# Layer 0 shared attention: key and value projections scaled in place in PSUM, value low parts on VectorE

**Trace summary.** The page is one execution under the profiler, slowest core; times in us unless marked ns, Lnnn a source line. Parts: engine busy times, 40 slices in busy tenths (PEclk is TensorE's granted clock), DMA queues, the critical chain, the costliest instruction groups (busy, mean ns, idle before and its releaser), DMA issues. The chain is left out here.

```text
span 5478.5 us, 110304 instructions
## 1 busy us (share of the span) xinstructions
PE 4705.0 (86%) x43448; PEld 3266.8 (60%) x43448; DVE 3166.7 (58%) x6640; ACT 2488.8 (45%) x5391; POOL 2329.8 (43%) x2354
## 2 busy tenths in 40 slices
PE   5788888795999997789979999659979999977898
PEld 3466666683566666655556666435546666667565
DVE  4667766345666664444456666646556666654444
ACT  2565655321566652254435556322225666511554
POOL 1466766300566660033326666323316666600332
PEclk8899999866999996699989999779989999966899
DMA  1433333001433330011033443111113334200110
GB/s 51 155 98 115 102 113 95 16 0 38 109 102 96 97 84 8 19 46 46 31 83 99 116 109 98 29 46 37 47 46 101 96 98 115 64 14 2 54 46 31
DMA packets 238296, 376.95 MB, mean 69 GB/s; under 512 B 87696, under 2 KB 154616, under 8 KB 237626
## 3 DMA queue, kind: packets, MB, share of 16 engines
q1 hardware_dynamic: 237888, 371.31, 23.8%
HBM read 208.73 MB, written 28.54 MB: 43 GB/s over the span
## 5 line engine op out<-in xcount | busy, mean ns | idle before, releaser
L1853 DVE TENSOR_REDUCE cross_top_parts<-cross_score_ps 128x1 f32<-128x512 f32 (+3 forms) x1536 | 844.5, 570 | 513.3 <-PE cross_score_ps L1577 510.9
L1553 POOL TENSOR_TENSOR cross_probs_low<-cross_probs 128x512 f16<-128x512 f32 (+1 forms) x768 | 657.5, 881 | 955.4 <-ACT cross_probs L1779 955.0
L1553 POOL TENSOR_TENSOR cross_probs_low<-x_norm_t 128x512 f16<-128x512 f32 (+1 forms) x768 | 659.1, 880 | 338.4 <-ACT x_norm_t L1779 338.0
L2215 PE MATMUL ffn_up_ps<-ffn_xnt_high,ffn_w_up_high 128*128 128x512 f16 x992 | 390.2, 393 | 150.1 <-POOL ffn_w_up_low L2172 83.9
L2318 DVE TENSOR_TENSOR ffn_hid_low<-ffn_hid_piece,ffn_hid_high 128x512 f16<-128x512 f32 (+1 forms) x384 | 384.9, 1009 | 198.8 <-ACT ffn_hid_piece L2270 99.4
L1592 PE MATMUL cross_weight_ps<-cross_q_parts,cross_k_rows 98*128 98x128 f16 (+3 forms) x4992 | 469.4, 225 | 34.0 <-issue 13.6
L1577 PE MATMUL cross_score_ps<-cross_k_rows,cross_q_parts 33*128 33x512 f16 (+3 forms) x1280 | 436.5, 347 | 30.7 <-DVE cross_top_parts L1853 16.3
L1592 PEld LDWEIGHTS cross_weight_ps<-cross_q_parts,cross_k_rows 98*128 98x128 f16 (+3 forms) x4992 | 343.9, 101 | 176.7 <-issue 107.7
L2233 PE MATMUL ffn_out_ps<-ffn_w_down_high,ffn_hid_high 128*128 128x256 f16 (+1 forms) x1536 | 419.7, 273 | 8.2 <-DVE ffn_hid_low L2318 8.2
L2233 PE MATMUL ffn_out_ps<-ffn_w_down_low,ffn_hid_high 128*128 128x256 f16 (+1 forms) x1536 | 418.4, 272 | 0.0
L2233 PE MATMUL ffn_out_ps<-ffn_w_down_high,ffn_hid_low 128*128 128x256 f16 (+1 forms) x1536 | 418.4, 272 | 0.0
(11 more groups left out here) (307 smaller groups left out, 11007.0 us busy)
## 6 DMA issues: line engine op xcount, KB each, us to landing
cross_k_rows<-cross_k_high SPq DMA_DIRECT2D x768, 100.1 KB, 2.2
cross_k_rows<-cross_k_low SPq DMA_DIRECT2D x384, 100.1 KB, 2.2
cross_ctx_high<-kept_ctx_high SPq DMA_DIRECT2D x45, 800.5 KB
cross_ctx_low<-kept_ctx_low SPq DMA_DIRECT2D x45, 800.5 KB
x_res<-in_ctx SPq DMA_DIRECT2D x48, 512.0 KB, 5.3
cross_ctx<-in_ctx_t SPq DMA_DIRECT2D x15, 1601.0 KB, 7.6
kept_ctx_high<-cross_ctx_high SPq DMA_DIRECT2D x16, 800.5 KB, 10.2
kept_ctx_low<-cross_ctx_low SPq DMA_DIRECT2D x16, 800.5 KB, 11.5
```

Source lines behind the costliest of these rows:

```text
L1553: pool.tensor_tensor(probs_low[u % 2][0:m, t0:t0 + k, :], probs[u % 2][0:m, t0:t0 + k, :], upper_half(m, u % 2, t0, t0 + k), ALU.subtract) ...
L1853: dve.tensor_reduce(top_parts[:, u % 2, n:n + 1], score_ps[n % 2][:, 0:w], AX.X, ALU.max).then_inc(part_found, 1)
L2215: mm = pe.matmul(bank[0:w, :], wp[:, c, part * hidden + a:part * hidden + a + w], xp[:, c, h * BANK:(h + 1) * BANK], start=(c == 0 and j = ...
```

**Timings so far.**

- median of 3 runs: 5487.01 us (5479.67 to 5492.6)
- the profiled execution's own time: 5480.31 us
- its span: 5478.5 us
- TensorE (PE) busy: 4705.0 us, 86%
- VectorE (DVE) busy: 3166.7 us, 58%
- ScalarE (ACT) busy: 2488.8 us, 45%
- GpSimd (POOL) busy: 2329.8 us, 43%
- mean granted TensorE clock: 0.889

**Computes.**

```python
c = layer_norm(ctx) * cln_g + cln_b          # (16, 1601, 256)
q = xn @ Wq                                  # 16 heads of 64
k, v = split(c @ Wkv)                        # (16, 1601, 64) each
o = softmax(q @ k.T * 64**-0.5) @ v          # (16, 16 heads, 64, 64)
x = x + o @ Wo
```

**Patch.** The scaling writes back into its own PSUM bank, and the tile `cut` is gone with the waits that guarded it. High and low parts of keys and values read the bank. The low parts of the values move from GpSimd to VectorE, behind the second score reduction of the unit, where the keys' are. The fill bank is chosen by the number of the group (alternating) and no longer by the slot (2u, always bank 0 in the loop), and is given back to TensorE when the low part is made, not after the scaling.

```diff
@@ -594,7 +594,6 @@
         v_parts = [s.sb(f"v_parts{i}", [P, KT, 2, dv + 1], F16) for i in range(2)]
 
         spare = core.xn[:, :, :].rearrange("p t f -> p (t f)")
-        cut = spare[:, 0:2 * BANK].rearrange("p (n f) -> p n f", n=2)
         mixed = spare[:, 2 * BANK:4 * BANK].rearrange("p (n u f) -> p n u f", n=2, u=UNITS)
         probs = [s.sb("probs", [P, KT, P]),
                  core.xnt[:, :, :].rearrange("p c t -> p (c t)")[:, 0:KT * P].rearrange("p (t q) -> p t q", q=P)]
@@ -650,16 +649,12 @@
             parts = [(P, t0, t0 + len(full))] if full else []
             return parts + ([(TAIL, KT - 1, KT)] if len(full) < k else [])
 
-        def cut_number(kind, n, nb):
-
-            return (NK + NV) * nb + n + (NK if kind == "v" else 0)
-
         def fill_free(eng, kind, n, nb):
 
             if kind == "k":
-                eng.wait_ge(k_cut, NK * nb + n + 1)
+                eng.wait_ge(k_split, NK * nb + n + 1)
             elif kind == "v":
-                eng.wait_ge(v_cut, NV * nb + n + 1)
+                eng.wait_ge(v_split, NV * nb + n + 1)
             else:
                 eng.wait_ge(rstd_copied, nb + 1)
 
@@ -774,17 +769,6 @@
                     pool.tensor_tensor(column_piece(ctx_low[q], n), column_piece(ctx, n), column_piece(ctx_high[q], n),
                                        ALU.subtract).then_inc(ctx_split, 1)
 
-                def values_low(n, nb, q):
-
-                    pool.wait_ge(v_high_done, NV * nb + n + 1)
-                    t0 = v_groups[n][0]
-                    for m, t1, t2 in key_rows(*v_groups[n]):
-                        piece = cut[0:m, cut_number("v", n, nb) % 2, (t1 - t0) * dv:(t2 - t0) * dv].rearrange(
-                            "p (t f) -> p t f", f=dv)
-                        done = pool.tensor_tensor(v_parts[q][0:m, t1:t2, 1, 0:dv], piece, v_parts[q][0:m, t1:t2, 0, 0:dv],
-                                                  ALU.subtract)
-                    done.then_inc(v_split, 1)
-
                 def make_low(b, u):
 
                     for g, (t0, k) in enumerate(key_groups):
@@ -795,8 +779,6 @@
 
                 for n in range(NCP):
                     context_low(n, 0, 0)
-                for n in range(NV):
-                    values_low(n, 0, 0)
                 for n in range(NCP):
                     context_low(n, 1, 1)
                 make_low(0, 0)
@@ -805,9 +787,6 @@
                     for u in range(UNITS):
                         if project or u + 1 < UNITS:
                             make_low(*after(b, u, 1))
-                        for slot in (2 * u, 2 * u + 1):
-                            if project and fills[slot] and fills[slot][0] == "v":
-                                values_low(fills[slot][1], b + 1, 1 - q)
                         if prepare:
                             for n in context_units[u]:
                                 context_low(n, b + 2, q)
@@ -971,7 +950,7 @@
                         if project and fills[2 * u]:
                             kind, n = fills[2 * u]
                             pe.wait_ge(ctx_split, NCP * (b + 1) + (DC * (n + 1) if kind == "k" else NCP))
-                            do_fill(kind, n, b + 1, 2 * u)
+                            do_fill(kind, n, b + 1, n)
                         if ahead:
                             weights(*after(b, u, 1), 2)
                         if ahead_3:
@@ -1019,18 +998,18 @@
 
                 def high_of_fill(kind, n, nb):
                     q = nb % 2
-                    at = cut_number(kind, n, nb) % 2
+                    bank = fill_ps[n % 2]
                     if kind == "k":
                         a, w = key_cols[n]
                         act.wait_ge(k_cut, NK * nb + n + 1)
-                        act.activation(k_rows[q][0:kd, a:a + w], cut[0:kd, at, 0:w], ACT.Identity,
+                        act.activation(k_rows[q][0:kd, a:a + w], bank[0:kd, 0:w], ACT.Identity,
                                        bias=k_bias[0:kd, :]).then_inc(k_high_done, 1)
                     else:
                         t0 = v_groups[n][0]
                         act.wait_ge(v_cut, NV * nb + n + 1)
                         for m, t1, t2 in key_rows(*v_groups[n]):
-                            done = act.activation(v_parts[q][0:m, t1:t2, 0, 0:dv], cut[
-                                0:m, at, (t1 - t0) * dv:(t2 - t0) * dv].rearrange("p (t f) -> p t f", f=dv), ACT.Copy)
+                            done = act.activation(v_parts[q][0:m, t1:t2, 0, 0:dv], bank[
+                                0:m, (t1 - t0) * dv:(t2 - t0) * dv].rearrange("p (t f) -> p t f", f=dv), ACT.Copy)
                         done.then_inc(v_high_done, 1)
 
                 def exps(b, u, g):
@@ -1161,39 +1140,42 @@
                     dve.tensor_reduce(top_cols[:, u % 2, :], top_parts[:, u % 2, :], AX.X, ALU.max,
                                       negate=True).then_inc(top_found, 1)
 
-                def cut_of_fill(kind, n, nb, bank):
+                def cut_of_fill(kind, n, nb):
                     q = nb % 2
-                    at = cut_number(kind, n, nb) % 2
+                    bank = fill_ps[n % 2]
                     if kind == "k":
                         a, w = key_cols[n]
                         dve.wait_ge(k_projected, NK * nb + n + 1)
                         if n == 0:
                             dve.wait_ge(rstd_in, 16 * (nb + 1))
-                            if nb:
-                                dve.wait_ge(v_split, NV * nb)
-                        elif n >= 2:
-                            dve.wait_ge(k_split, NK * nb + n - 1)
-                        dve.tensor_tensor(cut[0:kd, at, 0:w], bank[0:kd, 0:w], rstd_rows[:, a:a + w],
+                        dve.tensor_tensor(bank[0:kd, 0:w], bank[0:kd, 0:w], rstd_rows[:, a:a + w],
                                           ALU.mult).then_inc(k_cut, 1)
                     else:
                         t0 = v_groups[n][0]
                         dve.wait_ge(v_projected, NV * nb + n + 1)
-                        dve.wait_ge(k_split, NK * (nb + 1))
                         for m, t1, t2 in key_rows(*v_groups[n]):
-                            rows = slice((t1 - t0) * dv, (t2 - t0) * dv)
+                            piece = bank[0:m, (t1 - t0) * dv:(t2 - t0) * dv].rearrange("p (t f) -> p t f", f=dv)
                             done = dve.tensor_tensor(
-                                cut[0:m, at, rows].rearrange("p (t f) -> p t f", f=dv),
-                                bank[0:m, rows].rearrange("p (t f) -> p t f", f=dv),
-                                rstd_cols[q][0:m, t1:t2].unsqueeze(2).broadcast_to([m, t2 - t1, dv]), ALU.mult)
+                                piece, piece, rstd_cols[q][0:m, t1:t2].unsqueeze(2).broadcast_to([m, t2 - t1, dv]), ALU.mult)
                         done.then_inc(v_cut, 1)
 
-                def low_of_keys(n, nb):
+                def low_of_fill(kind, n, nb):
                     q = nb % 2
-                    a, w = key_cols[n]
-                    dve.wait_ge(k_high_done, NK * nb + n + 1)
-                    dve.scalar_tensor_tensor(out=k_rows[q][kd:2 * kd, a:a + w], in0=cut[0:kd, cut_number("k", n, nb) % 2, 0:w],
-                                             scalar=k_bias[0:kd, :], in1=k_rows[q][0:kd, a:a + w],
-                                             op0=ALU.add, op1=ALU.subtract).then_inc(k_split, 1)
+                    bank = fill_ps[n % 2]
+                    if kind == "k":
+                        a, w = key_cols[n]
+                        dve.wait_ge(k_high_done, NK * nb + n + 1)
+                        dve.scalar_tensor_tensor(out=k_rows[q][kd:2 * kd, a:a + w], in0=bank[0:kd, 0:w],
+                                                 scalar=k_bias[0:kd, :], in1=k_rows[q][0:kd, a:a + w],
+                                                 op0=ALU.add, op1=ALU.subtract).then_inc(k_split, 1)
+                    else:
+                        t0 = v_groups[n][0]
+                        dve.wait_ge(v_high_done, NV * nb + n + 1)
+                        for m, t1, t2 in key_rows(*v_groups[n]):
+                            piece = bank[0:m, (t1 - t0) * dv:(t2 - t0) * dv].rearrange("p (t f) -> p t f", f=dv)
+                            done = dve.tensor_tensor(v_parts[q][0:m, t1:t2, 1, 0:dv], piece, v_parts[q][0:m, t1:t2, 0, 0:dv],
+                                                     ALU.subtract)
+                        done.then_inc(v_split, 1)
 
                 def low_queries(n):
 
@@ -1250,10 +1232,9 @@
                 dve.tensor_tensor(w_low[:, :, :], w_gained[:, :, :], w_high[:, :, :], ALU.subtract).then_inc(w_split, 1)
                 for n in range(2, NQ):
                     low_queries(n)
-                for n, (kind, i) in enumerate(first_fills[1:]):
-                    cut_of_fill(kind, i, 0, fill_ps[n % 2])
-                    if kind == "k":
-                        low_of_keys(i, 0)
```

(9 more changed lines are left out.)

**Estimate beforehand.** Layer 0's batch loop was taken as bound by TensorE feeding VectorE with scores, a chain breaking once per batch. 102 - 5 - 20 = 77 us saved gave 5410 us, 8 times in 10 between 5360 and 5455.

**After the run.** Change in run time: -1.7%.

| | before | after |
|---|---|---|
| median | 5487.19 us (5479.67 to 5492.6, 4 runs) | 5391.45 us (5389.35 to 5393.81, 4 runs) |
| span of the profiled run | 5478.5 us | 5392.0 us |
| mean granted TensorE clock | 0.889 | 0.902 |

The ratio is 0.9827, 95% interval 0.981 to 0.9844: 95.7 us less. All of it comes from layer 0's attention. Its last weight product starts at 917.1 us instead of 1009.7, with the first at 205.8 us in both; the stages behind it kept their length within 7 us. In its loop the long instruction of the earlier trace rows came every 52.0 us (262.27 to 938.62, 13 batches); its successor comes every 45.7 us (259.63 to 853.13).

A forecast was written before the change was run, and what follows sets the result against it.

The forecast's parts named there:

- the end of the hold takes 6.8 us off each batch: Layer 0's loop, first key group's low part: 4.57 us waiting plus 2.25 us clock saved per batch, 102 us.
- the value low parts cost 5 us on VectorE: Layer 0: three value low parts per batch, at most 0.75 us each, where VectorE waits for fills; 5 us charged.
- part comes back as a wait for the third raw group: Layer 0's statistics: VectorE may wait up to 3.7 us per batch; TensorE charged 1.3 us per batch, 20 us.
- TensorE wouldn't wait for the fill banks: Layer 0's fill banks: released later but now alternating, so no TensorE wait on them expected; no charge.
- The way to the other side: Layer 0's key low part still held by GpSimd, value low parts add 35 us: 5522 us; slower given 0.03.

**Why the forecast held, and which terms of it were wrong.**

**The main cause: VectorE was shut out behind GpSimd once per batch, and TensorE lost its score banks and then its clock.** Before, the low part of the first key group read two SBUF operands and took 5.6 us in 14 of 15 batches, where 0.75 us is its own time; it ended 0.54 or 0.55 us after an unbroken run of GpSimd instructions. TensorE waited 4.57 us for a score bank, and then ran for 5.9 us at a granted clock of 0.50, its lower level. After, the same operation reads a PSUM bank and one SBUF operand and never takes more than 746 ns.

Three runs show the parts of this. With the keys alone scaled in PSUM and the values as before (the keys' half alone), the low part started in the middle of the same GpSimd run, with 5.08 us of it to go, and took 0.74 us: two operands in SBUF are a condition. With GpSimd's probability low parts halved and nothing of VectorE changed, the longest low part was 747 ns and the time 5372.15 us, in a single run: GpSimd's run is the other condition. And with the hold put back as reductions of PSUM (4.27 us, no part of GpSimd's) the changed kernel went from 5391.45 to 5448.99 us: the length of the hold costs the time.

In the whole change the long hold is removed twice over. The operand from PSUM ends it, and so does taking the value low parts off GpSimd: with only that half of the change, and the keys' operands both in SBUF, the low part came 0.14 us before the end of GpSimd's run and took 0.75 us. The forecast had only the first way. A shorter hold, at the last key group, is removed by the keys' half only (see below).

The Trainium skill, page "SBUF — State Buffer", section "Who interferes with whom", says that a VectorE instruction with two SBUF inputs contends with a GpSimd instruction that reads SBUF, while one with at most one SBUF input doesn't, outside the two-port performance modes. The trace agrees: 5.62 us against 0.74 us beside the same run. The Trainium skill, the same page, section "SBUF: two separate sides", says that whichever starts first holds the shared ports for the whole instruction. Here VectorE stayed out while six GpSimd instructions ran, from 523.20 to about 528.07 us (its end at 528.81 less its own 0.74), so the measured length is that of the run.

**The forecast that the end of the hold takes 6.8 us off each batch (4.57 us of waiting, 2.25 us of clock; 102 us in 15 batches) had the right mechanism, but the price was put together wrongly and a term was missing.** The loop's period fell by 6.4 us (52.0 to 45.7), new waits included, where 5.1 us (77 us over 15 batches) were forecast as the sum of all terms.

- It counted 15 batches, from the mean of the low parts (2261 ns); 14 had the hold.
- It read the half clock from 531 us on, 1.4 us late: TensorE was busy at 0.50 for 5.91 us, which is up to 2.95 us of loss instead of 2.25.
- All the same the price was somewhat too high. The hold of 4.27 us cost 81 us against the kernel with the change and the raw group queued first, in which nothing waits for that group either; the forecast's price, for 4.87 us beyond the low part's own time, would make it 102 x 4.27 / 4.87 = 89 us. Scaled back to 4.87 us and 14 batches, 81 us are 86 us where 102 were forecast.
- Missing was a second, short shut-out: the last key group's low part (64x65) took 1.02 us instead of 0.28, in a stretch in which VectorE was full, so TensorE waited 1.66 us in 13 batches and its clock fell in 9 of them. With only the keys put back into SBUF the long hold stayed away, the short one didn't (1.45 us), and the time was 5418.78 us, 37 us more by the ratios (0.9895 against 0.9827; their intervals leave 19 to 56 us). The hold of 1.02 us will have cost less. I had read the mean of the full-width parts and not that of the 65-column ones.

**The forecast that the value low parts cost 5 us on VectorE was wrong in sign.** They take 0.69 us, or 0.42 + 0.22 us, of VectorE per group. TensorE's wait for the 1/deviation columns, behind them on VectorE, grew from 0.3 to 1.0 us per batch, but no time was lost by it that shows. Off GpSimd they let the last context low part come earlier, and with it the transfers that wait for it. With the keys' half alone the time was 5433.52 us (ratio 0.9912): VectorE's statistics waited 5.0 us per batch for the raw context group that is queued behind these transfers, instead of 3.3, TensorE 2.14 us instead of 1.06 in the batches looked at, and the clock fell to 0.50. With the raw group queued first, the keys' half alone gives 5371.38 us (0.9795), the whole change 5367.8 us (0.98): no difference is left.

**The forecast that part comes back as a wait for the third raw group (the transfer of context rows from which VectorE makes statistics for the batch after next) was right, in kind and size.** It had up to 3.7 us per batch on VectorE and 20 us in all; the wait was 3.3 us per batch (46.8 us in 14), and without it the time fell by 24 us by the medians, 15 us by the ratios.

**The forecast that TensorE wouldn't wait for the fill banks was right**: no wait on their release is among those of the loop. That the single bank of before would have been as good is shown with the keys' half and the raw group first (5371.38 us), where the loop still uses one.

**The way to the other side (shut out all the same, through the second operand in SBUF, 5522 us) didn't occur**: with the keys' half alone the one SBUF operand was free of it in 14 batches of 14, in the middle of GpSimd's run.

So 77 us were forecast and 95.7 measured. The hold's price was some 16 us too high, the short shut-out wasn't in the sum, and the value low parts stood in it as a cost of 5 us. That the forecast came within 19 us owes something to luck, as the first error took off part of the other two. With 86 us for the long hold and 20 us for the raw group, some 30 us are left for the short one, an estimate by difference.

TensorE's clock carries much of it. Over 13 periods it was 0.92 on average before and 1.00 after. That is a shortfall of some 4 us in each period of 52.0 us, which is the most that the clock can have of the 6.4 us, since it costs nothing while TensorE waits. The Trainium skill, page "TensorE: Matmul & The Clock Gate", section "What's actually happening", says that the clock is set by how busy the engine has been recently and has two levels only. This trace agrees: 1.00 and 0.50, with values between them only in windows that hold a change of level.

What stays open: why GpSimd's run kept VectorE out past every boundary between instructions at the first key group, a 65-row piece at 525.87 us among them, while at the last group VectorE got in ahead of the run's final, 65-row piece. This wasn't tried.

**What to carry to other kernels.**

Look for single instructions whose maximum is far above their median, and read in the timeline what ends with them: a VectorE instruction with two SBUF operands beside a busy GpSimd should get one operand from PSUM, or come where GpSimd has a gap. Price such a hold by TensorE's wait and by the clock behind it, and look also for the short holds in stretches where VectorE is full. When a stall goes, ask which transfer was hidden by it, and queue that one first. And when a stall has gone, check that its cause was still there to be avoided: here GpSimd's run was all but over when the low part came, and only a half of the change by itself showed what the PSUM operand does.

**What the runs showed of the hardware that was not expected.**

- A VectorE instruction with two SBUF operands was kept out for a whole back-to-back run of six GpSimd instructions (4.9 us), not for one; one that came 0.14 us before the end of a run lost nothing (0.75 us), and one with a PSUM operand lost nothing in the middle of the run (0.74 us).
- With the keys' half alone TensorE waits 1.5 to 3.5 us behind the late statistics in 13 batches, and its clock fell to 0.50 beside that wait in 12 of them. It fell at waits of 1.52 and 1.60 us, and at one of 2.38 us (at 718.55 us) it stayed at 1.00; so the length of this wait alone doesn't decide it. In the whole change it stayed at 1.00 after waits of 1.06 us and fell once in the loop, beside one of 1.83 us.
- Seven reductions of 0.67 us each, back to back from PSUM, took 4.27 us together, 0.61 us each.
